# Matmuls on a constant before each score pair, and the rope addition on GpSimd

## The diff under test

Four edits: `p1` starts with 12 matmuls of the identity with zeros into the v projection's PSUM buffer; the rope addition goes from VectorE to GpSimd, behind GpSimd's own product, with one t2b buffer instead of two and `s_qkT` now counting finished additions; the wait for the projection stands before the first score matmul instead of before the 16 matmuls on the identity that open `p2a`; and each pair of score matmuls gets a 128x128x512 matmul of the identity with zeros ahead of it, into the slot that the first score matmul then overwrites.

```diff
--- before.py
+++ after.py
@@ -289,6 +289,8 @@
                 b_rstd = self.s_rstd.n
                 b_vev = self.s_vev.n
 
+                self.warm(psv[0][:, 0:512], 12)
+
                 def st_load(t):
                     sl = t % 2
                     lsem = self.s_ldx if sl == 0 else self.s_ldxb
@@ -432,12 +434,9 @@
                        for i in range(2)]
                 t1b = [self.sb(scb, f"t1b{s}_{i}", [128, 512], F32)
                        for i in range(2)]
-                t2b = [self.sb(scb, f"t2b{s}_{i}", [128, 512], F32)
-                       for i in range(2)]
+                t2b = self.sb(scb, f"t2b{s}", [128, 512], F32)
                 psq = self.psq
                 self.qkT_base = self.s_qkT.n
-                b_add = self.s_macc.n
-                self.rope_done = (self.s_macc, b_add + NH * self.NQB)
                 self.vev_base = b_vev
                 b_qk = self.s_qk.n
                 b_rope = self.s_rope.n
@@ -487,25 +486,24 @@
                              .then_inc(self.s_rope.h, 1)))
                         v_rope = self.s_rope.inc()
 
-                        w_t2 = b_add + i - 1 if i >= 2 else 0
-
-                        def _gp(e, qb=qb, sl=i % 2, w=v_rope, wo=w_t2):
+                        c1 = self.s_chg.inc()
+                        w_own = b_qkT + i if i >= 1 else 0
+
+                        def _gp(e, h=h, qb=qb, sl=i % 2, w=v_rope, c1=c1,
+                                wo=w_own):
                             e.wait_ge(self.s_rope.h, w)
                             if wo:
-                                e.wait_ge(self.s_macc.h, wo)
-                            e.tensor_mul(t2b[sl][:, :], qks[sl][:, :],
+                                e.wait_ge(self.s_qkT.h, wo)
+                            e.tensor_mul(t2b[:, :], qks[sl][:, :],
                                          self.ropeB[:, qb * 512:qb * 512 + 512]) \
+                             .then_inc(self.s_chg.h, 1)
+                            e.wait_ge(self.s_chg.h, c1)
+                            e.tensor_add(qkT[:, h * S + qb * 512:
+                                             h * S + qb * 512 + 512],
+                                         t1b[sl][:, :], t2b[:, :]) \
                              .then_inc(self.s_qkT.h, 1)
                         self.add("gpsimd", _gp)
-                        v_gp = self.s_qkT.inc()
-                        self.add("vector", lambda e, h=h, qb=qb, sl=i % 2,
-                                 w=v_gp: (
-                            e.wait_ge(self.s_qkT.h, w),
-                            e.tensor_add(qkT[:, h * S + qb * 512:
-                                             h * S + qb * 512 + 512],
-                                         t1b[sl][:, :], t2b[sl][:, :])
-                             .then_inc(self.s_macc.h, 1)))
-                        self.s_macc.inc()
+                        self.s_qkT.inc()
 
     def p2a(self, s, sc1, qkT, vsb, attnT):
         S, NQB = self.S, self.NQB
@@ -518,8 +516,6 @@
             posb = [self.ps(sc, f"po{s}_{i}", [128, 512], F32) for i in range(2)]
             pso = posb
 
-            self.add("tensor", lambda e, rd=self.rope_done:
-                     e.wait_ge(rd[0].h, rd[1]))
             self.warm(pss6[:, 1024:1536], 16)
             pending = None
 
@@ -597,7 +593,9 @@
                             qcol = (2 * (h // 2)) * S
                             kcol = (2 * (h // 2) + 1) * S
                             hb = 64 * (h % 2)
-                            w_head = 0
+                            w_head = (self.qkT_base + NH * NQB
+                                      if (h == 0 and qb == 0 and pl == 0)
+                                      else 0)
 
                             def _smm(e, qb=qb, j0=j0, sl2=sl2, wf=w_free,
                                      qcol=qcol, kcol=kcol, hb=hb, wh=w_head):
@@ -605,6 +603,11 @@
                                     e.wait_ge(self.s_qkT.h, wh)
                                 if wf:
                                     e.wait_ge(self.s_exp.h, wf)
+                                e.matmul(pss[sl2][:, 0:512],
+                                         self.ident[:, 0:128],
+                                         self.ident[:, 128:640],
+                                         start=True, stop=True,
+                                         skip_group_check=True)
                                 for jj in (j0, j0 + 1):
                                     e.matmul(pss[sl2][:, (jj % 2) * 512:
                                                       (jj % 2) * 512 + 512],
```

## What the kernel has to compute

```python
x = x + attn(layernorm(x))
x = x + ffn(layernorm(x))

def attn(x):                                  # per sequence
    q, k, v = split(x @ W_qkv.T)              # 16 heads of 64
    q, k = rope(q), rope(k)                   # r1 = x1*cos - x2*sin; r2 = x1*sin + x2*cos
    p = softmax(causal(q @ k.T / 8))
    return (p @ v) @ W_o.T

def ffn(x):                                   # per sequence
    z = layernorm(x) * g + b
    probs = softmax(batchnorm(mean_over_S(z)) @ Wr + br)
    idx, gate = argmax(probs), max(probs)
    return (relu(z @ W_down[idx] + b_down[idx]) @ W_up[idx] + b_up[idx]) * gate
```

## Where the time went without the edit

| | before |
|---|---|
| time, median of 2 runs | 6164.6 us (6149.09 to 6180.11) |
| profiled execution | 6175.5 us, its span 6173.6 us (slowest core) |
| mean granted clock of TensorE | 0.652 on one die, 0.660 on the other |
| TensorE matmuls, busy | 4192.6 us (68%) |
| VectorE / ScalarE / GpSimd, busy | 2397.9 / 1631.2 / 1090.7 us |
| exponential, 128x1024 on ScalarE | 1280 of them, mean 1111 ns |
| score matmuls (L609) / PT x v (L543) | 1198.7 / 1061.3 us busy |

### Its profile

One profiled execution on the slowest core, in us unless ns is written; L12 is line 12 of the kernel. 1 busy time (PEld: TensorE's weight loads), 2 busy tenths in 40 slices (PEclk: granted clock), 3 DMA queues, 4 the chain that ended last, 5 costly groups with the idle time before them and its releaser, 6 DMA issues. The chain is left out here.

```text
span 6173.6 us, 47435 instructions; the slowest of 8 cores (6133.9 to 6173.6 us)
## 1 busy us (share of the span) xinstructions
PE 4192.6 (68%) x11476; PEld 1248.3 (20%) x11476; DVE 2397.9 (39%) x2817; ACT 1631.2 (26%) x1983; POOL 1090.7 (18%) x1480
## 2 busy tenths in 40 slices
PE   0155899986345599999336579999643559999843
PEld 0022222222112222222002222222211212222211
DVE  1145333333434433333434533333344453333344
ACT  0000455540000055552000035555100005555300
POOL 0003100002232300000340310000133130000033
PEclk9989655556569955556558975555656895555565
DMA  5410000001031000001021000000203100000101
GB/s 139 122 43 19 1 1 1 1 19 54 11 113 26 12 1 1 1 1 65 7 89 48 21 4 1 1 1 1 72 0 112 33 16 1 1 1 1 47 26 65
DMA packets 151776, 180.64 MB, mean 29 GB/s; under 512 B 89823, under 2 KB 110559, under 8 KB 151015
## 3 DMA queue, kind: packets, MB, share of 16 engines
q1 hardware_dynamic: 151532, 177.61, 9.2%
HBM read 133.54 MB, written 44.04 MB: 29 GB/s over the span
## 5 line engine op out<-in xcount | busy, mean ns | idle before, releaser
L637 ACT ACTIVATE PT<-pss,ecol_s 128x1024 bf16<-128x1024 f32 x1280 | 1356.5, 1111 | 1520.7 <-PE pss L609 1514.2
L575 DVE RECIPROCAL rb<-po 64x512 f32<-64x512 f32 x256 | 859.8, 3359 | 1887.9 <-PE po L565 1887.9
L609 PE MATMUL pss<-qkT 64*128 64x512 bf16 x2560 | 1198.7, 621 | 2.1 <-ACT PT L637 2.1
L543 PE MATMUL po<-PT,v 128*65 128x512 bf16 (+3 forms) x2560 | 1061.3, 569 | 1.4 <-POOL PT L654 1.0
L472 PE MATMUL psq<-u1T,wqk 128*128 128x512 bf16 x2048 | 481.8, 378 | 390.9 <-DVE t1b L485 390.9
L654 POOL TENSOR_SCALAR_AFFINE_SELECT PT<-PT 128x128 bf16<-128x128 bf16 x1024 | 275.0, 292 | 2647.8 <-ACT PT L637 2647.1
L565 PE MATMUL po<-lr,ones_s 1*64 1x512 f32 x512 | 491.7, 1061 | 241.4 <-ACT lr L558 241.4
L496 POOL TENSOR_TENSOR t2b<-qks,ropeB_s 128x512 f32<-128x512 f32 x256 | 323.6, 1264 | 1174.0 <-DVE t1b L485 1174.0
L543 PEld LDWEIGHTS po<-PT,v 128*65 128x65 bf16 x2560 | 349.8, 162 | 822.7 <-issue 787.0
L609 PEld LDWEIGHTS pss<-qkT 64*128 64x128 bf16 x2560 | 269.1, 126 | 1071.2 <-issue 1069.0
L876 PE MATMUL psz<-t,ones_s 128*1 128x512 f32 x256 | 224.6, 1031 | 367.9 <-DVE t L865 367.9
(11 more groups left out here) (96 smaller groups left out, 2194.7 us busy)
## 6 DMA issues: line engine op xcount, KB each, us to landing
xb<-x SPq DMA_DIRECT2D x64, 512.0 KB, 4.0
xr<-x SPq DMA_DIRECT2D x64, 512.0 KB, 4.2
out<-x2o SPq DMA_DIRECT2D x64, 512.0 KB, 2.7
wqk<-wqk_b SPq DMA_DIRECT2D x64, 256.0 KB, 3.0
cbuf_f<-wqk SPq DMA_DIRECT2D x16, 512.0 KB, 4.7
wvb<-wv_b SPq DMA_DIRECT2D x32, 256.0 KB
wob<-wo_b SPq DMA_DIRECT2D x32, 256.0 KB
wqk_b<-cbuf_b SPq DMA_DIRECT2D x16, 256.0 KB, 2.8
```

What stands on the lines that cost most here:

```text
L543: e.matmul(pso[i_hqb % 2][0:65, sigma:512], vsb[:, j * NH * 66 + h * 66: j * NH * 66 + h * 66 + 65], PT[:, sl4 * 512 + sigma: sl4 * 512 + ...
L575: e.reciprocal(rb[sl][:, :], posb[sl][64:128, :])
L609: e.matmul(pss[sl2][:, (jj % 2) * 512: (jj % 2) * 512 + 512], qkT[hb:hb + 64, kcol + jj * 128: kcol + (jj + 1) * 128], qkT[hb:hb + 64, qco ...
L637: e.activation(PT[:, slot0 * 512: slot0 * 512 + 1024], pss[sl2][:, :], AF.Exp, bias=self.ecol[:, 1:2], scale=0.125) \
```

## On the chip

The edit saved 4.2% of the run time.

The changed kernel takes 5902.8 us (median of 11 runs, 5893.1 to 5935.5) against 6166.3 us (10 runs) before: a ratio of 0.958, 95% interval 0.956 to 0.960, faster by 4.2%. Three parts of the page of the changed kernel, whose profiled run took 5901.6 us on a span of 5899.6 us: the busy table, the picture of the span, and the rows of the three kinds of attention matmul.

The account below looks back on a forecast made before the run. It took TensorE at clock 0.50 to bound attention and a loop through three engines the q/k projection: 6165 + 580 (added matmuls) - 185 (addition on GpSimd) = about 6560 us, range 5450 to 6650.

Parts of the forecast that it names:

- the other case: In attention, the added full matmul lifts the clock: some 820 us off, about 5,160 us in all; faster by over 2%: 0.33.
- the clock: In attention, priced as staying at 0.50: 1280 added matmuls x 0.455 us, about 580 us more, nearly all on the path.
- the case of a clock that is up for part of the time: In attention, a clock lifted only part of the time ends between about 5,160 and 6560 us; no chance of its own.
- The other end: In attention, five matmuls at 0.236 us make 1.18 us a pair instead of 1.82; with the projection's gain about 5,160 us.
- The filling of the array: On TensorE, filling seems to count: clock 1.00 at 54% busy in the projection, 0.50 at 91% in half-filled attention.
- The end of a block: In attention, a 1.93 us one-row f32 product after a 0.95 us wait should drop a clock that had risen.
- The forecast was 185 us: In the q/k projection, GpSimd's step becomes about 2.75 us, against 3.48; 0.73 us off each of 256 steps.
- the 16 warm-up matmuls: The prediction said only that the warm-up matmuls fall into waits and count for nothing; it gave no number of them.

## Afterwards

### Why the prediction was wrong

It said 6560 us, slower by 6%, with a range of 5450 to 6650 us and a chance of 0.59 for slower; the kernel takes 5902.8 us, 4.2% faster than before. The time lies in the range, which was made wide for the other case, and the direction was missed.

**The main cause.** Two parts of the change make it faster. The rope addition on GpSimd, with the wait that went behind the warm-up matmuls, takes 186 us off the q/k projection; with these and no added matmul the kernel took 5974.4 us. And a full 128x128x512 matmul on zeros ahead of each score pair lifts the granted clock in attention from 0.50 to 0.69: attention went from 2943 us without it to 2874 with it, a net gain of some 70 us. At a clock that stays low these matmuls would cost some 690 us (0.54 each, an estimate from the length of steps that ran wholly at the lower level), so the higher clock gives back some 760. Alone in the kernel before, the matmul took the time from 6168.6 to 6087.8 us.

**The step that failed** was the clock. The prediction priced the added matmul at the clock of before, 1280 x 0.455 = 580 us, "nearly all on the path", and took one full matmul in five as too few to lift it. At a low clock the kernel would indeed be slower: with the same matmul on 64 rows the clock stayed at 0.50, and the kernel took 6502.2 us, 528 us more than without any, near the 6560 us forecast. The full one at that clock costs more than the 0.455 us forecast, 0.54. But the clock didn't stay: 718 of 1504 steps of two pairs ran at the upper level throughout (2.59 us against 4.74 at the lower). What was wrong is that nothing in the trace of before could tell that one in five is too few. It had two points, 0.50 with half-filled matmuls at 91% busy and 1.00 with full ones at 54%, and nothing between; the outcome lay between, and the prediction gave its weight to one end. It named the case of a clock that is up for part of the time in half a sentence, and gave it no time of its own. That case was the one that came. The other end, all of attention at the upper level at 1.18 us for a pair and 5,160 us in all, lay outside its own range; where the clock was up, a pair took 2.59 / 2 = 1.30 us.

**The filling of the array decides, as it said.** With the added matmul cut to 64 rows the clock in attention was 0.50, with all 128 it was 0.69. With two full matmuls in each block's wait and none among the scores, TensorE was busy 99.40 us of 100 and the clock was 0.50. The Trainium skill, page "TensorE: Matmul & The Clock Gate", section "What's actually happening", says that the gate is set by "how busy the PE has been recently". If busy means busy time, this case's traces contradict it: 99% busy, nearly all with matmuls of 64 rows or 65 columns, is at the lower level, 54% busy with 128 x 128 ones at the upper.

**The end of a block takes the clock back, as it said.** In the trace the added matmul takes 0.39 us ahead of and just behind the end of a block and 0.61 us from 0.86 us later on; behind 240 eight-pair blocks the first added matmul was at the upper level every time, the second in 9%. With two full matmuls put into the 0.92 us wait there, the clock in attention was 0.91 to 0.93 and the kernel took 5372.1 us; the same two put where TensorE doesn't wait gave 5880.8 us. The same page of the Trainium skill, section "HAM oscillation — how this bites in real kernels", describes a clock that falls in waits between bursts, waits of several microseconds for DMA; here holes of 0.92 us of waiting and 1.04 us of one-row matmuls were enough, among matmuls four in five of which fill about half of the array.

**The projection came out right, in part by luck.** The forecast was 185 us, by a step of 2.75 us; measured were 186 us, with a step of 2.82 us. Two errors cancel: the step gave 63 x 0.66 x 4 = 166 us, and the 16 warm-up matmuls, forecast to count for nothing, had stood behind a wait of 7.33 us for 5.17 us and now run inside it, which gives the rest. GpSimd's operations took 1.26 and 1.27 us beside VectorE's, as they had taken 1.27 before, when VectorE sat waiting. The Trainium skill, page "GPSIMD Engine Reference", section "1. Specifications", gives contention with VectorE instructions that have two SBUF inputs; the trace agrees so far as it goes, since those left to VectorE here read PSUM, and the one with two SBUF inputs is the one that was moved.

**The net of the added matmul hangs on the block.** Blocks of eight pairs fell from 16.79 to 14.07 us, blocks of six hardly moved (13.21 to 13.07), blocks of four rose from 9.55 to 11.63: the clock must climb anew behind the end of a block, and a block of four ends, or nearly so, before it does. Blocks of two fell, from 5.88 to 5.49 us, since they stand behind a block of eight and begin at the upper level. How the gain goes with other shares of full work was not measured; only these mixtures were.

### What to carry to other kernels

If a stretch shows TensorE nearly always busy at a granted clock of 0.50, look at how much of the array its matmuls fill, not only at how busy it is. A full matmul on a constant among half-filled ones can give back more than it takes (some 760 against 690 us here), and the place for more of them is the wait that breaks the row: two in a wait of 0.92 us were worth 531 us. When such a matmul is priced, price it at both levels and give the case between a time of its own. A half-filled twin of it, at the same place, shows whether the filling counts, and gives a lower bound of its bare cost (0.425 us here, where the full one costs 0.54).

### What the runs showed that had not been expected

- TensorE was 99.40% busy and at the lower level of 1.2 GHz, with matmuls of 64 rows or 65 columns, one-row ones, and two full ones for each block.
- The clock answers to matmuls whose results are all zeros: the stationary operand is the identity, the moving one 512 columns of zeros (0.69 against 0.50 without them).
- At the lower level a full matmul among 64-row ones costs more than a 64-row one in its place, 0.54 against 0.43 us: the weights of the scores are loaded some 0.54 us behind its start, and not at once.
- The gain is steep: 0.50 with none, 0.69 with one full matmul for each pair (5902.8 us), 0.93 with two more in each block's wait (5372.1 us), but 0.50 with those two alone (5931.5 us).
- With two full matmuls for each block outside the wait, which even at the 0.32 us that one takes at the upper level would cost some 160 us, attention was 37 us shorter than with the change alone (2837 against 2874 us).
